# One block for the first stage and the convolution, with eight skip buffers and late additions

**Profile.** How to read it: one execution, slowest core, us unless ns; L and a number is a source line. 1 busy time by engine, 2 the same in 40 slices (tenths; PEclk the granted TensorE clock), 3 DMA queues, 4 the chain that set the end, 5 groups by cost and what they waited for, 6 DMA issues and landing times.

```text
span 609.8 us, 8676 instructions; the slowest of 8 cores (604.1 to 609.8 us)
## 1 busy us (share of the span) xinstructions
PE 554.5 (91%) x3297; PEld 380.6 (62%) x3297; DVE 520.0 (85%) x787; ACT 266.8 (44%) x308; POOL 258.7 (42%) x183
## 2 busy tenths in 40 slices
PE   1886899999999999997989999999999879888998
PEld 1552787887877888886557734444454445565675
DVE  2699599999998999999787379999796898999983
ACT  2655222322222322230653211115556578898891
POOL 0365877665665666744132100018667620300300
PEclk9999799999999999999899989999999989998999
DMA  7935077889796888882200700000000200000000
GB/s 216 269 103 123 7 93 120 135 104 120 104 104 113 87 107 95 98 91 27 86 1 2 190 0 1 1 0 2 0 1 0 70 1 2 2 2 1 2 19 18
DMA packets 24099, 38.38 MB, mean 63 GB/s; under 512 B 3605, under 2 KB 8469, under 8 KB 24058
## 3 DMA queue, kind: packets, MB, share of 16 engines
q1 hardware_dynamic: 24058, 37.83, 37.4%
HBM read 37.14 MB, written 0.69 MB: 62 GB/s over the span
## 4 chain that ended last, share of the span: by engine, by line
PE 30%; DVE 17%; issue 3%; ACT 1%; POOL 0%; DVEq 0%; ACTq 0%
PE psum L942 13%; DVE sb_work L1800 6%; PE psum L1649 2%; PE psum L1000 2%; PE psum L1614 2%; PE psum L969 2%; PE psum L1603 2%; DVE sb_choice L1174 1%; PE psum L993 1%; DVE sb_x L1116 1%; PE psum L1024 1%; PE psum L1632 1%; PE psum L947 1%; PE psum L1701 1%; PE psum L1716 1%
## 5 line engine op out<-in xcount | busy, mean ns | idle before, releaser
L584 POOL TENSOR_TENSOR sb_region_c<-sb_region_a,sb_region_b 128x2048 f32<-128x2048 f32 x31 | 116.3, 3752 | 59.9 <-DVE sb_kv_low L645 53.3
L628 PE MATMUL psum<-sb_kv_high,sb_windows_high 128*128 128x512 f32 x320 | 126.2, 394 | 5.0 <-PEq L295 2.8
L573 ACT CAST sb_kv_high<-sb_region_c 128x2048 fp32r<-128x2048 f32 x31 | 59.2, 1908 | 157.5 <-PE psum L628 149.3
L942 PE MATMUL psum<-sb_region_d,sb_region_b 128*128 128x512 f32 x256 | 125.3, 614 | 0.9 <-DVE sb_work L1269 0.9
L628 PE MATMUL psum<-sb_kv_low,sb_windows_high 128*128 128x512 f32 x320 | 125.7, 393 | 0.0
L628 PE MATMUL psum<-sb_kv_high,sb_windows_low 128*128 128x512 f32 x320 | 125.5, 392 | 0.0
L1800 DVE TENSOR_SCALAR_CACHE_REDUCE sb_work<-psum,sb_small 128x1024 f32<-128x1024 f32 x64 | 79.6, 1277 | 2.5 <-PE psum L1603 2.1
L645 DVE TENSOR_TENSOR sb_kv_low<-sb_region_c,sb_kv_high 128x1792 fp32r<-128x1792 f32 x31 | 73.5, 2372 | 6.0 <-ACT sb_kv_high L573 6.0
L670 DVE TENSOR_TENSOR sb_region_c<-psum,sb_turned_ctx 128x2048 f32<-128x2048 f32 x31 | 71.1, 2292 | 5.9 <-PE psum L628 3.4
L628 PEld LDWEIGHTS psum<-sb_kv_high,sb_windows_high 128*128 128x128 f32 x320 | 60.8, 190 | 19.7 <-issue 7.0
L675 DVE TENSOR_REDUCE sb_region_a<-sb_region_c 128x256 f32<-128x2048 f32 x31 | 70.5, 2274 | 0.0
(11 more groups left out here) (259 smaller groups left out, 821.2 us busy)
## 6 DMA issues: line engine op xcount, KB each, us to landing
sb_windows_high<-k_parts SPq DMA_DIRECT2D x32, 256.0 KB, 5.9
sb_windows_low<-k_parts SPq DMA_DIRECT2D x32, 256.0 KB, 7.5
sb_x<-x SPq DMA_DIRECT2D x4, 1024.0 KB, 12.1
sb_region_c<-ctx SPq DMA_DIRECT2D x16, 256.0 KB, 5.9
sb_turned_ctx<-ctx_turned SPq DMA_DIRECT2D x32, 128.0 KB, 3.1
sb_region_d<-L_xattn_Wkv SPq DMA_DIRECT2D x4, 512.0 KB, 4.0
sb_keys<-L_ffn_weight SPq DMA_DIRECT2D x1, 1024.0 KB, 6.7
sb_x<-L_ffn_expert_w SPq DMA_DIRECT2D x1, 1024.0 KB
```

Source lines behind the costliest of these rows:

```text
L573: nc.scalar.copy(m.kv_high[:, u, :], m.kv[:, u, :]).then_inc(kv_high, 1)
L584: nc.gpsimd.tensor_tensor(four(m.kv[:, g % 2, :]), v[:, :, g, :].unsqueeze(2).to_broadcast(shape), c[:, :, g, :].unsqueeze(3).to_broadcast ...
L628: last = nc.tensor.matmul(m.psum[:, NC * u + lc, :], weights, rows[:, u, chunk], start=(mc == 0 and n == 0), stop=(mc == lc and n == len(p ...
L942: last = nc.tensor.matmul(out[:, u, :], cT[:, c, t, :], m.w_kv[:, c, column:column + D], start=(c == 0), stop=(c == NC - 1 and n < NT))
```

**Old kernel.**

| | us |
|---|---|
| time, median of 3 runs | 611.25 (609.4 to 611.3) |
| the profiled execution's own time | 611.63 |
| its span, slowest core | 609.8 |
| spans of the eight cores | 604.1 to 609.8 |
| TensorE busy, share of the span | 554.5, 91% |
| VectorE busy | 520.0, 85% |
| GpSimd busy | 258.7, 42% |
| ScalarE busy | 266.8, 44% |

**Computes.**

```python
# x, ctx: (8, 256, 512).  First statement of the reference:
x = x + tanh(g_xattn[0]) * long_conv(layernorm(x), k, fside, ctx, ctx, 8)

def long_conv(v, k, bias, x1, x2, num_heads):
    kv = vr[:, :, :, None, :] * x2r[:, :, None, :, :]       # outer products in groups of 8
    y = irfft(rfft(kv, n=2 * L) * rfft(k, n=2 * L))[..., :L]  # causal convolution along L = 512
    y = y + kv * skip                                        # the skip term, from fside
    return einsum('bhijl,bhil->bhjl', y, x1r)
# after it: a routed expert layer, a quantised cross attention, a ternary layer
```

**Change tried.**

- Both stages stand in one block. load_and_transpose returns its five instruction streams, and convolve calls each at the head of the stream of the same engine. TensorE waits for the last transposed tiles before group 0, and for the last gated skip rows before group 1, whose PSUM banks hold the skip sums.
- There are eight skip buffers instead of four. GpSimd adds tiles 0 to 7 in the first stage, and tiles 8 to 15 in the convolution, one after every third group from group 2 on.
- The products of group 0 are formed by GpSimd after its addition of tile 7, then those of group 1 and, once ctx buffers 0 to 3 are free, of group 2. Groups 0 and 1 have places outside the ctx buffers.
- VectorE takes the moments of groups 1, 2 and 3 at other places of its order, and the third load of x is issued two ctx tiles earlier.

```diff
-    m.kv = c[:, 0:4096].rearrange("p (u n) -> p u n", u=2)
-    m.skip_stage = c[:, 6144:6144 + GROUP * D].rearrange("p (u n) -> p u n", u=GROUP)
+    m.skip_rows = [c[:, 6144 + u * D:6144 + (u + 1) * D] for u in range(GROUP)]
+    m.kv = [m.first_kv, d[:, 0:2048], *(c[:, 2048 * (g % 2):2048 * (g % 2 + 1)] for g in range(2, NG))]
...
+        moments(0)
...
+        for t in range(3):
+            skip_product(t)
+        moments(1)
+        skip_gate(0)
+        skip_product(3)
+        for t in range(1, GROUP):
+            skip_gate(t)
+        for t in range(GROUP, NT):
+            skip_product(t)
+            if t > GROUP:
+                skip_gate(t - 1)
+            if t == GROUP + 1:
+                moments(2)
+            if t == 2 * GROUP - 1:
+                moments(3)
+            if t == NT - 2:
+                first_low()
+        skip_gate(NT - 1)
...
+        pool.wait_ge(consts_ready, 2)
+        deviations(0)
+        deviations(1)
+        for t in range(GROUP):
+            skip_add(pool, t)
+        deviations(2)
+        for t in range(GROUP, 2 * GROUP):
+            if t == 2 * GROUP - 1:
+                deviations(3)
+            skip_add(pool, t)
...
+    LATE_ADDS = range(2, 2 + 3 * (NT - S_BUFFERS), 3)
...
+            s.gpsimd(pool)
+            form(0)
             form(1)
             form(2)
             for g in range(1, NG):
                 split_last(g)
                 if g + 2 < NG:
                     form(g + 2)
-            for n, t in enumerate(m.last_tiles):
-
-
-                nc.gpsimd.tensor_tensor(m.x[:, t, :], m.x[:, t, :], m.skip_stage[:, n, :], ALU.add)
+                if g in LATE_ADDS:
+                    s.skip_add(pool, S_BUFFERS + LATE_ADDS.index(g))
...
         def _(pe):
+            s.tensor(pe)
             for g in range(NG):
...
+                if g == 0:
+
+
+                    pe.wait_ge(s.xT_taken, NT)
+                    pe.wait_ge(s.cT_taken, NT)
+                if g == 1:
+                    pe.wait_ge(s.skip_ready, NT)
```

More of the change, by code:

```diff
@@ L33 @@
 C_BUFFERS = 8
+S_BUFFERS = 8
 T_BUFFERS = 3
@@ L263, in load_and_transpose @@
     TILES = [*range(0, NT, NQ), *range(1, NT, NQ)]
-    m.last_tiles = TILES[-GROUP:]
     def tiles_of(g):
@@ L288, in load_and_transpose @@
     ps = m.psum
-    GROUPS = NT // GROUP
     TURNS = 3
-    FIRST_AT = NT // 2 + 2
+    HIGH_AT = NT - GROUP
     X_BANK, C_BANK, SKIP_BANK = 0, TURNS, 2 * TURNS
[L295 to L444, removed]
-            def turn_c(t):
-                u = t % C_BUFFERS
-                pe.wait_ge(c_loaded[u], 16 * (t // C_BUFFERS + 1))
-                if t >= TURNS:
-                    pe.wait_ge(cT_taken, t - TURNS + 1)
-                for c in range(NC):
-                    last = nc.tensor.transpose(ps[:, C_BANK + t % TURNS, c * P:(c + 1) * P],
-                                               m.c_stage[:, u, c * P:(c + 1) * P], m.ident[:])
-                last.then_inc(cT_done, 1)
-            def sum_skip(t):
-                if t == 0:
-                    pe.wait_ge(gates_loaded, 16 * len(gating))
-                pe.wait_ge(skip_products, t + 1)
-                if t >= 2:
-                    pe.wait_ge(skip_ready, t - 1)
-                nc.tensor.matmul(ps[:, SKIP_BANK + t % 2, :], m.same_group[:], m.skip_stage[:, t % GROUP, :],
-                                 start=True, stop=True).then_inc(skip_sums, 1)
-            pe.wait_ge(ident_loaded, 16)
-            pe.wait_ge(consts_ready, 2)
-            for t in range(TURNS):
-                turn_c(t)
-            for t in range(NT):
-                turn_x(t)
-                if t + TURNS < NT:
-                    turn_c(t + TURNS)
-                if t:
-                    sum_skip(t - 1)
-            sum_skip(NT - 1)
-        @block.scalar
-        def _(act):
-            act.wait_ge(gates_loaded, 16 * len(gating))
-            nc.scalar.activation(m.gates[:], m.gates[:], ACT.Tanh).then_inc(gates_ready, 1)
-            act.wait_ge(ident_loaded, 16)
-            nc.scalar.copy(m.ident16[:], m.ident[:]).then_inc(ident_copied, 1)
-            nc.scalar.copy(m.identb[:], m.ident[:]).then_inc(ident_copied, 1)
-            act.wait_ge(k_loaded, 16)
-            nc.scalar.copy(m.k_parts_of_rows[0], m.k_rows).then_inc(k_high_ready, 1)
-            def normalise(t):
-                u = t % GROUP
-                if u == 0:
-                    act.wait_ge(rstd_ready, 2 * (t // GROUP + 1))
-                if t >= GROUP:
-                    act.wait_ge(xT_done, t - GROUP + 1)
-                    act.wait_ge(skip_products, t - GROUP + 1)
-                nc.scalar.activation(m.xn_stage[:, u, :], m.x[:, TILES[t], :], ACT.Identity,
-                                     bias=m.shift[:, TILES[t]:TILES[t] + 1], scale=m.rstd[:, TILES[t], :]).then_inc(xn_ready, 1)
-            def take(t, done, rowsT, bank, taken):
-                act.wait_ge(done, t + 1)
-                nc.scalar.copy(rowsT[:, :, TILES[t], :], ps[:, bank + t % TURNS, :].rearrange("p (c k) -> p c k", c=NC)).then_inc(taken, 1)
-            for t in range(TURNS):
-                take(t, cT_done, cT, C_BANK, cT_taken)
-            normalise(0)
-            normalise(1)
-            for t in range(NT):
-                if t == FIRST_AT + 2:
-                    act.wait_ge(first_ready, 1)
-                    nc.scalar.copy(m.kv_high[:, 0, :], m.first_kv).then_inc(first_high, 1)
-                if t + 2 < NT:
-                    normalise(t + 2)
-                take(t, xT_done, vT, X_BANK, xT_taken)
-                if t + TURNS < NT:
-                    take(t + TURNS, cT_done, cT, C_BANK, cT_taken)
@@ L522, in convolve, with sync, load_x, load_c @@
-def convolve(nc, m, io, sem):
-    products_ready = sem("products_ready")
+    def sync(sp):
+        def load_x(g):
+            sp.dma_start(m.x[:, tiles_of(g), :], x_dram[:, tiles_of(g), :]).then_inc(x_loaded[g], 16)
+        def load_c(n):
+            u = n % C_BUFFERS
+            sp.dma_start(m.c_stage[:, u, :], c_dram[TILES[n]]).then_inc(c_loaded[u], 16)
+        sp.dma_start(m.ident[:], io["identity"]).then_inc(ident_loaded, 16)
+        sp.dma_start(m.k_rows, io["k_reversed"]).then_inc(k_loaded, 16)
+        load_x(0)
+        for dst, src in gating:
+            sp.dma_start(dst, src).then_inc(gates_loaded, 16)
+        for t in range(GROUP):
+            load_c(t)
+        load_x(1)
+        for t in range(GROUP, C_BUFFERS - 2):
+            load_c(t)
+        load_x(2)
+        for t in range(C_BUFFERS - 2, C_BUFFERS):
+            load_c(t)
+        load_x(3)
+        for dst, src in smalls:
+            sp.dma_start(dst, src).then_inc(small_loaded, 16)
+        for t in range(C_BUFFERS, NT):
+            sp.wait_ge(cT_done, t - C_BUFFERS + 1)
+            sp.wait_ge(skip_ready, t - C_BUFFERS + 1)
+            load_c(t)
+            if t == C_BUFFERS:
+                sp.wait_ge(k_low_ready, 1)
+                for part, rows in enumerate(m.k_parts_of_rows):
+                    sp.dma_start(io["k_parts"][part], rows.bitcast(F32)).then_inc(k_stored, 16)
+        sp.wait_ge(k_stored, 32)
+        for g in range(T_BUFFERS):
+            load_windows(sp, m, io, g)
+        for g in range(2):
+            load_turned_ctx(sp, m, io, g)
@@ new lines, in vector, with moments, skip_product, skip_gate @@
+    def vector(dve):
+        def moments(g):
+            dve.wait_ge(x_loaded[g], 16)
+            for n in range(GROUP * g, GROUP * (g + 1)):
+                nc.vector.bn_stats(m.stats[:, TILES[n], :], m.x[:, TILES[n], :]).then_inc(stats_done, 1)
+            for n in range(GROUP * g, GROUP * (g + 1)):
+                dve.wait_ge(stats_done, n + 1)
+                nc.vector.bn_aggr(m.mean_var[:, TILES[n], :], m.stats[:, TILES[n], :]).then_inc(ln_step, 1)
+            tiles = tiles_of(g)
+            dve.wait_ge(ln_step, (GROUP + 2) * (g + 1) - 2)
+            nc.vector.tensor_scalar(m.var_eps[:, tiles], m.mean_var[:, tiles, 1], LN_EPS, None, ALU.add).then_inc(ln_step, 1)
+            nc.vector.tensor_scalar(m.shift[:, tiles], m.mean_var[:, tiles, 0], -1.0, None, ALU.mult).then_inc(ln_step, 1)
+        def skip_product(t):
+            dve.wait_ge(xn_ready, t + 1)
+            dve.wait_ge(c_loaded[t % C_BUFFERS], 16 * (t // C_BUFFERS + 1))
+            if t >= S_BUFFERS:
+                dve.wait_ge(skip_added, t - S_BUFFERS + 1)
+            nc.vector.scalar_tensor_tensor(m.skip_rows[t % S_BUFFERS], m.xn_stage[:, t % GROUP, :], m.skip_w[:, TILES[t] % NQ:TILES[t] % NQ + 1],
+                                           m.c_stage[:, t % C_BUFFERS, :], ALU.mult, ALU.mult).then_inc(skip_products, 1)
+        def skip_gate(t):
+            dve.wait_ge(skip_sums, t + 1)
+            nc.vector.scalar_tensor_tensor(m.skip_rows[t % S_BUFFERS], ps[:, SKIP_BANK + t % 2, :], m.gates[:, 0:1],
+                                           m.c_stage[:, t % C_BUFFERS, :], ALU.mult, ALU.mult).then_inc(skip_ready, 1)
```

(135 more changed lines are left out.)

5 lines of the change are left out of this document (3 added, 2 removed).

**Forecast.** VectorE's stream was taken to bound the first stage, TensorE and VectorE, both nearly full, the convolution. An earlier begin of 5 us plus 1 us of clock minus 0.5 us for additions gave 5.5 us: 605.8 us, range 600.5 to 610.5.

**After the run.** The edit cost 0.86% of the run time.

| | before | changed |
|---|---|---|
| time, median | 611.25 us | 617.42 us |
| ratio, 95% interval | | 1.0086 (1.0059 to 1.0114) |
| span of the profiled execution | 609.8 us | 615.6 us |
| convolution begins, median of the eight cores | 62.7 us | 68.6 us |
| its last matmul begins, median of the eight cores | 283.7 us | 288.6 us |

The kernel became slower by 0.86%. Two of the five runs of the changed kernel were disturbed on one die; the ratio leaves them out, and so do the medians in the table of the experiments, 615.78 us for this kernel. Begin and end of the convolution are read from the first and the last matmul row of each core. It begins 5.9 us later. Its length, taken core by core, has a median of 219.6 us after 220.1, and from its last matmul to the end of the span the cores take a median of 323.7 us in both: the loss lies ahead of it.

What follows compares the result with a forecast made beforehand.

Steps and rivals of the forecast that it cites:

- 11 us out and 6 us in: Ahead of the convolution: about 11 us of VectorE work, waits and entry removed, against 6 us of new holding up by GpSimd.
- VectorE's stream bounds the first stage, so what counts is when the convolution begins: First stage: VectorE bounds it until 62.1 us; the convolution, with both engines nearly full, should begin about 5 us earlier.
- 6 us for freed buffers and earlier moments: First stage, VectorE: freed buffers and moments taken earlier were estimated to save 6 us of the about 11 us.
- 2.28 us of VectorE work and the common entry leave the path: Before the convolution: group 0 products, 2.28 us, leave VectorE; the common entry, ahead of which TensorE idled 2.75 us, goes.
- GpSimd's three products hold VectorE up by 6 us: First stage: three GpSimd products of 3.7 us beside skip products hold up VectorE instructions reading two SBUF operands, costing 6 us.
- the strongest case on the other side: Three products cost the first stage 9 us, late additions 5.6 us, no clock gained: about 615 us; chance of slower 0.08.
- 1 us of granted clock comes back: First convolution group, mean granted clock 0.59 over 62 to 70 us: with no pause before it, 1 us was expected back.
- late additions in the convolution cost 0.5 us: Convolution: eight GpSimd additions of about 1.3 us now run within it; most is absorbed, 0.5 us counted lost.

**Why the prediction was wrong.**

The time forecast was 605.8 us, with 600.5 to 610.5 us; it came out at 617.42 us. The convolution was to begin 5 us earlier and began 5.9 us later, at 68.6 instead of 62.7 us (medians of the cores).

The main cause is that GpSimd's products of the first groups now run beside VectorE's skip products. A skip product takes 0.74 us, and 3.54 us when a GpSimd product of 128 x 2048 is in progress. With the products of groups 1 and 2 held back until all skip products were formed, and nothing else changed, the convolution began at 62.2 us instead of 68.6 and the kernel took 613.48 us, 1.0032 (1.0012 to 1.0053) of the kernel before instead of 1.0086 (1.0059 to 1.0114). The second cause is that the moments of the last four tiles, group 3, came 5.0 us later (medians over the cores: 43.2 instead of 38.2 us). The forecast had counted the first cause, at 6 us. It had not counted the second, and put a gain in its place: that is the step that failed.

The pieces add up. Between the moments of the last tiles and the convolution about 7.9 us of VectorE work and waits were taken out and 8.7 us of holding came in (an estimate from one core, where five skip products took 1.26, 3.54, 3.53, 2.85 and 1.21 us). With the moments 5.0 us later this gives a begin 5.8 us later; 5.9 were measured. The forecast had 11 us out and 6 us in.

- Step "VectorE's stream bounds the first stage, so what counts is when the convolution begins": right. The convolution moved by 5.9 us at its begin and by 4.9 us at its end, and took 219.6 us instead of 220.1.
- Step "6 us for freed buffers and earlier moments": wrong, and for the moments in sign. The buffers did free VectorE: in the kernel before, three skip products behind these moments each stood 0.60 us and then took 1.65 us instead of 0.74, 4.5 us in all, and these waits are gone. But the new order puts the moments of group 2 behind the gate of tile 4. That gate needs a sum which on TensorE stands behind the transposition of ctx tile 8, and tile 8 isn't there: on core 0 TensorE waited 5.47 us and VectorE 6.13. In the kernel before those moments ran while tile 8 was still in flight. Moving them ahead of that gate, or moving the sum ahead of the transposition, gave back 1.8 and 1.7 us of the convolution's begin, as VectorE only stood before the next gate. Tile 8 itself came later, because the earlier gates release further loads behind it sooner: with tile 9 issued only after tile 8 had landed, tile 8 was turned at 31.9 instead of 34.2 us, the convolution began 2.6 us earlier and the kernel took 613.67 us, a ratio of 1.0041 (1.0016 to 1.0067).
- Step "2.28 us of VectorE work and the common entry leave the path": true as to what was removed; it did not reach the end. From the moments of group 3 to the convolution it was 24.6 us before and 25.4 us after.
- Step "GpSimd's three products hold VectorE up by 6 us": right in mechanism and too small. Groups 1 and 2 alone cost 6.0 us of that stretch (25.4 against 19.4 us with them held back), and one product beside group 0's still took 3.54 instead of 0.74 us: together about 8.8 us. The 9 us had been set aside as the strongest case on the other side, together with a loss from late additions, of which no sign was seen.
- Step "1 us of granted clock comes back": not seen. Over the first 8 us from the first matmul of the convolution the mean granted clock, median of the cores, was 0.80 before and 0.80 after: a part of the first matmuls still ran at the lower level, 1.2 GHz. The 0.59 that the forecast started from was the lowest of the eight cores, which ran from 0.59 to 1.00 over 62 to 70 us. Ahead of the convolution TensorE had waited for VectorE's last skip products, 2.87 us on one core, and after the wait of 5.47 us for tile 8 four transpositions took 1.12 us that take 0.60 at the full clock. With the products of groups 1 and 2 held back six cores did run at 1.00 over these 8 us. These same six then stood 1.6 to 1.7 us for the low part of group 1, where the two cores at 0.79 and 0.86 did not, and the convolution took 221.8 us: where the clock came back, the time went into that wait.
- Step "late additions in the convolution cost 0.5 us": no loss was seen, but 0.5 us can't be resolved, as the length of the convolution ranged from 219.6 to 222.8 us over the nine kernels, and no run took the additions out. VectorE's low part took 2,358 ns after 2,372, and GpSimd's rose from 853 to 1,218 ns in a stretch where it has time.

The Trainium skill, "SBUF — State Buffer", section "Who interferes with whom", says that a VectorE instruction with two SBUF inputs contends with a GpSimd instruction that reads SBUF, and that one with at most one SBUF input does not, outside the modes that use two ports. The trace agrees on both: the skip products (two operands of 128 x 512 in SBUF) took up to 3.54 us beside GpSimd's forming, and the gates between them, which read one of theirs from PSUM, 0.74 us.

Moving VectorE's 2.28 us to GpSimd thus took no load off: the same work takes 3.7 us there and holds VectorE for most of it. With the products of groups 1 and 2 late, the moments of group 2 ahead and the sum of tile 4 ahead, the changed kernel took 610.66 us, ratio 0.9976 (0.9961 to 0.9990) to the kernel before. So the one block and the eight skip buffers, with the order repaired, bring a quarter of a per cent.

What stays open is why tile 8 still came about 1 us later than before with tile 9 held, why the moments of the last tiles still came 3.1 us later with those three edits together, and what the forming of group 0 on GpSimd costs by itself; no run undid it alone. No run joined the held tile 9 to the other edits.

**What to carry to other kernels.**

Before work is moved from VectorE to GpSimd, look at what VectorE does at that time: if it has instructions with two SBUF operands, each can wait for the whole GpSimd instruction (here 3.54 instead of 0.74 us), and long instructions belong where VectorE reads PSUM or idles. Look also at what the gain runs into: of 6.4 us won at the begin of the convolution by holding products back, 4.9 us were left at its last matmul. When waits are removed, ask what stands next in each engine's order, above all which load: work that used to fill the time of a transfer can fall behind the instruction that waits for it. A load that is released earlier can put off the one that is needed first: here tile 8 was turned at 34.2 us, and at 31.9 us with the loads behind it held.

**What was not expected of the hardware.**

- Loads issued after a transfer on the same queue put it off. With tiles 9 to 11 and two stores issued soon behind it, a 256 KB tile came into use 9.2 us after its issue; with the loads behind it held, 7.5 us (core 3 in both). Over all sixteen ctx tiles the time from issue to landing had a median of 6.7 us in the kernel before, 8.3 us in the changed one and 7.4 us with tile 9 held (medians of the cores). The Trainium skill, "DMA: Bandwidth & Descriptors", section "Queues, rings and completion order", says that a later data descriptor may finish its write before an earlier one, and that completion is not first in, first out for one issuing engine. The runs show the later landing but no single descriptor, so whether this is the reason stays open.
- The hold between GpSimd and VectorE works both ways, by whole instructions. VectorE gets in between two GpSimd instructions in a row: two products of 3.7 us took 8.29 us. Cut in four, eight quarters took 10.49 us, and the longest held skip product 1.55 us instead of 3.54. About 1.1 us of the longer time is the price of cutting, estimated from the shortest quarter, 1.06 us against 3.7 us for a whole product.
